# Bias rows from four product-and-sum passes and two matmuls, and C's sums in another order

## What was changed

Eight passes of bias times power become four, for powers 1 to 4. GpSimd multiplies their sums by binomial factors, which it wrote into a small tile at the start, in two sets, and TensorE takes the first set against the identity and the second against the fourth power of R (whose products with the first four powers are powers 5 to 8). The sums of C are added in other places of VectorE's order: add_fr(0) before lt_low(2), five terms before x0T_low(0), two between the two x0T_low passes. The filler run after the second product of R has one matmul in place of five, and both transposes of x0 stand ahead of l2_last(0).

```diff
@@ -38,10 +38,10 @@
 GIANT = STEPS // 2
 
 WARM_UP = 22
-FILL_R = (5, 5, 5)
+FILL_R = (5, 5, 1)
 
 FR_READ = (4, 14)
-C_COMPLETE = (28, 36)
+C_COMPLETE = (26, 36)
 
 
 def shell_blocks(t_count):
@@ -100,7 +100,8 @@
 
         C = sb("C", [P, 2, GIANT, P])
         C_hi, C_lo = pair("C", [P, 2, GIANT, P])
-        b_products, b_powers, b_rowsT = sb("b_products", [P, STEPS, P]), sb("b_powers", [P, STEPS]), sb("b_rowsT", [STEPS, P])
+        b_products, b_powers, b_scaled = sb("b_products", [P, GIANT, P]), sb("b_powers", [P, GIANT]), sb("b_scaled", [P, 2, GIANT])
+        binomials, b_rowsT = sb("binomials", [P, 2, GIANT]), sb("b_rowsT", [GIANT, 2, P])
         G = sb("G", [P, GIANT, 2, P])
         B = sb("B", [P, T, GIANT * P])
 
@@ -147,8 +148,9 @@
         
         d_set, wTd_set, R_done, R_set, FR_done = (sem(n) for n in ("d_set", "wTd_set", "R_done", "R_set", "FR_done"))
         C_chain, C_hi_set, C_lo_set = (sem(n) for n in ("C_chain", "C_hi_set", "C_lo_set"))
-        b_powers_set, b_rowsT_done, b_rowsT_set, b_kept_set, G_set, B_set = (
-            sem(n) for n in ("b_powers_set", "b_rowsT_done", "b_rowsT_set", "b_kept_set", "G_set", "B_set"))
+        binomials_set, b_powers_set, b_scaled_set = (sem(n) for n in ("binomials_set", "b_powers_set", "b_scaled_set"))
+        b_rowsT_done, b_rowsT_set, b_kept_set, G_set, B_set = (
+            sem(n) for n in ("b_rowsT_done", "b_rowsT_set", "b_kept_set", "G_set", "B_set"))
 
         ln_chain, std_set, centered_set, normed1_set, x0_hi_set, x0_lo_set = (
             sem(n) for n in ("ln_chain", "std_set", "centered_set", "normed1_set", "x0_hi_set", "x0_lo_set"))
@@ -160,7 +162,7 @@
         step_done, S_set, S_hi_set, S_lo_set = sem("step_done"), sem("S_set"), sem("S_hi_set"), sem("S_lo_set")
         y_set, stored = sem("y_set"), sem("stored")
 
-        b_kept = nc.dram_tensor("b_kept", [STEPS, P], F32, kind="Internal").ap()
+        b_kept = nc.dram_tensor("b_kept", [2, GIANT, P], F32, kind="Internal").ap()
 
         block = ctx.enter_context(nc.Block())
 
@@ -177,9 +179,9 @@
                 sp.dma_start(xs[:, b], x_rows[b]).then_inc(x_in[b], 16)
             sp.dma_start(b_rows[:], fc_b.partition_broadcast(P)).then_inc(b_in, 16)
             sp.wait_ge(b_rowsT_set, 1)
-            sp.dma_start(b_kept, b_rowsT[:]).then_inc(b_kept_set, 16)
+            sp.dma_start(b_kept.rearrange("h i d -> i h d"), b_rowsT[:]).then_inc(b_kept_set, 16)
             sp.wait_ge(b_kept_set, 16)
-            sp.dma_start(G[:], b_kept.rearrange("j d -> (j d)").partition_broadcast(P)
+            sp.dma_start(G[:], b_kept.rearrange("h i d -> (h i d)").partition_broadcast(P)
                          .rearrange("p (j o d) -> p j o d", o=2, j=GIANT)).then_inc(G_set, 16)
             for t in range(T):
                 sp.wait_ge(y_set, t + 1)
@@ -194,6 +196,10 @@
                                     pattern=[[-1, P]], channel_multiplier=1).then_inc(ident_set, 1)
             pool.wait_ge(ident_set, 1)
             nc.gpsimd.tensor_scalar(dt_ident[:], ident[:], DT, None, ALU.mult).then_inc(dt_ident_set, 1)
+
+            for j in range(1, STEPS + 1):
+                ins = nc.gpsimd.memset(binomials[:, (j - 1) // GIANT, (j - 1) % GIANT:(j - 1) % GIANT + 1], float(comb(STEPS, j)))
+            ins.then_inc(binomials_set, 1)
 
             pool.wait_ge(gate_set, 1)
             for s in range(T):
@@ -222,6 +228,11 @@
             pool.wait_ge(ln_chain, 10)
             nc.gpsimd.tensor_tensor(rstd[:], newton[:], rstd0[:], ALU.mult).then_inc(ln_chain, 1)
 
+            pool.wait_ge(binomials_set, 1)
+            pool.wait_ge(b_powers_set, GIANT)
+            nc.gpsimd.tensor_tensor(b_scaled[:], b_powers[:].rearrange("p (o i) -> p o i", o=1).to_broadcast([P, 2, GIANT]),
+                                    binomials[:], ALU.mult).then_inc(b_scaled_set, 1)
+
             for t in range(T):
                 pool.wait_ge(q_set, NB * (t + 1))
                 nc.gpsimd.tensor_tensor(xq[:, t], q[:, t, :, GIANT - 1, :], xs[:, :, t, :], ALU.add).then_inc(xq_set, 1)
@@ -291,6 +302,11 @@
 
                 act.wait_ge(S_set, T * s + t + 1)
                 nc.scalar.activation(S_hi[(s + 1) % 2][:, t], S[:, t], ACT.Copy).then_inc(S_hi_set, 1)
+
+            def b_rows_whole():
+
+                act.wait_ge(b_rowsT_done, 1)
+                nc.scalar.activation(b_rowsT[:], ps_b[0:GIANT, 0:2 * P], ACT.Copy).then_inc(b_rowsT_set, 1)
 
             l_column(0)
             act.wait_ge(R_done, 3)
@@ -319,8 +335,7 @@
                     act.wait_ge(ln_chain, 11)
                 ins = nc.scalar.activation(normed[:, 1, t, :], centered[:, t, :], ACT.Copy, scale=rstd[:, T + t:T + t + 1])
             ins.then_inc(normed1_set, 1)
-            act.wait_ge(b_rowsT_done, 1)
-            nc.scalar.activation(b_rowsT[:], ps_b[0:STEPS, 0:P], ACT.Copy).then_inc(b_rowsT_set, 1)
+            b_rows_whole()
             x0T_whole(0)
             x0T_high(0)
             x0T_whole(1)
@@ -436,9 +451,11 @@
 
             def b_power_rows():
 
-                pe.wait_ge(b_powers_set, STEPS)
+                pe.wait_ge(b_scaled_set, 1)
                 pe.wait_ge(C_chain, FR_READ[0])
-                nc.tensor.transpose(ps_b[0:STEPS, 0:P], b_powers[:], ident[:]).then_inc(b_rowsT_done, 1)
+                nc.tensor.matmul(ps_b[0:GIANT, 0:P], b_scaled[:, 0, :], ident[:], start=True, stop=True)
+                nc.tensor.matmul(ps_b[0:GIANT, P:2 * P], b_scaled[:, 1, :], R[:, GIANT, :], start=True,
+                                 stop=True).then_inc(b_rowsT_done, 1)
 
             def q_of_x0(n):
 
@@ -515,8 +532,8 @@
             fr(1)
             b_power_rows()
             transpose_x0(0)
+            transpose_x0(1)
             l2_last(0)
-            transpose_x0(1)
             l2_last(1)
             l2_last(2)
             l2_last(3)
@@ -670,9 +687,9 @@
             def b_times_r(lo, hi):
 
                 dve.wait_ge(b_in, 16)
-                dve.wait_ge(R_set, 4 if hi > GIANT else 3)
+                dve.wait_ge(R_set, 3)
                 for j in range(lo, hi + 1):
-                    nc.vector.scalar_tensor_tensor(b_products[:, j - 1, :], R[:, j, :], float(comb(STEPS, j)), b_rows[:], ALU.mult,
+                    nc.vector.scalar_tensor_tensor(b_products[:, j - 1, :], R[:, j, :], 1.0, b_rows[:], ALU.mult,
                                                    ALU.mult, accum_out=b_powers[:, j - 1:j]).then_inc(b_powers_set, 1)
 
             def add_fr(n):
@@ -713,21 +730,22 @@
             make_l(3)
             dve.wait_ge(dt_ident_set, 1)
             dve.wait_ge(R_set, 3)
-            b_times_r(1, 3)
+            add_fr(0)
             lt_low(2)
             l_low(2)
             dve.wait_ge(std_set, 1)
             nc.vector.reciprocal(rstd0[:], std[:]).then_inc(ln_chain, 1)
-            b_times_r(4, STEPS)
+            b_times_r(1, GIANT)
             lt_low(3)
-            add_fr(0)
             dve.wait_ge(ln_chain, 11)
             normalize(0)
             l_low(3)
             dve.wait_ge(R_set, 4)
-            add_c(in_turn(r_terms(0, 2), r_terms(1, 2), r_terms(3, 2)))
+            add_c(in_turn(r_terms(0, 2), r_terms(1, 2), r_terms(2, 2)))
             add_fr(1)
+            add_c(in_turn(r_terms(4, 7), r_terms(0, 4)[2:]))
             x0T_low(0)
+            add_c(r_terms(0, 5)[4:] + r_terms(6, 7))
             x0T_low(1)
             x0_low(0)
             x0_low(1)
@@ -740,9 +758,9 @@
             first_s_low(1)
             l2_low(3)
             z_low(0)
-            add_c(in_turn(r_terms(2, 7), r_terms(0, 7)[2:], r_terms(4, 7), r_terms(6, 7)))
+            add_c(in_turn(r_terms(2, 7)[2:], r_terms(0, 7)[5:]))
             assert max(last_of_k[k] for k in range(0, STEPS, 2)) == C_COMPLETE[0]
-            add_c(in_turn(r_terms(1, 7)[2:4], r_terms(3, 4)[2:]))
+            add_c(in_turn(r_terms(1, 7)[2:4], r_terms(3, 4)))
             dve.wait_ge(C_hi_set, 1)
             lo_part(C_lo[:, 0], C[:, 0], C_hi[:, 0]).then_inc(C_lo_set, 1)
             z_low(1)
```

## What the kernel has to compute

```python
h = relu(layernorm(x))                        # x: 16 x 512 x 128, in the code x0
x0 = h
h = h @ fc_in_w.T + fc_in_b
w_eff = (w * clip(d, 0, 1)) @ w.T
for _ in range(8):                            # dt = 1/8
    f = sigmoid(alpha)[:, None] * 0.5 * (adj @ h - h) + h @ w_eff - h + x0
    h = h + dt * f
out = x + h
```

## The kernel as it stood

| what | value |
|---|---|
| median of 3 runs | 70.35 us (70.34 to 70.45) |
| the profiled execution: its own time | 70.17 us |
| its span, from first to last instruction | 68.0 us |
| TensorE busy | 64.3 us (95%), 402 instructions |
| VectorE busy | 50.3 us (74%), 147 instructions |
| ScalarE busy | 27.1 us (40%) |
| GpSimd busy | 9.4 us (14%) |
| VectorE, terms of C from R and C (L666) | 25 in 5.3 us busy |
| the chain of waits that ended last | PE 95%, DVE 1% |
| granted TensorE clock | 1.0 of full speed in every slice |
| ScalarE's copy of the third product of R ends; TensorE's next product of R starts | 7.22; 7.36 us |
| the five fillers ahead of transpose_l(0), start to next start | 6.62 to 6.92 us |
| four transposes of x0 that wait for nothing, start to next start | 21.26 to 21.62 us |
| GpSimd's last pass for rstd ends | 17.73 us |

### Its profile

The page is one execution under the profiler, slowest core; times in us unless marked ns, Lnnn a source line. Parts: engine busy times, 40 slices in busy tenths (PEclk is TensorE's granted clock), DMA queues, the critical chain, the costliest instruction groups (busy, mean ns, idle before and its releaser), DMA issues.

```text
span 68.0 us, 1142 instructions; the slowest of 8 cores (67.6 to 68.0 us)
## 1 busy us (share of the span) xinstructions
PE 64.3 (95%) x402; PEld 56.0 (82%) x402; DVE 50.3 (74%) x147; ACT 27.1 (40%) x61; POOL 9.4 (14%) x27
## 2 busy tenths in 40 slices
PE   4999999999999999999999999999999999999940
PEld 4987668878848898889999878887999999999930
DVE  0328598996999999999999939999763941880440
ACT  5752687946938985910333000222022520540000
POOL 4280000485300000000000002424120000000000
PEclk9999999999999999999999999999999999999999
DMA  0959970000000472000000000000000000000062
GB/s 0 165 132 295 259 217 13 0 10 0 5 0 2 89 171 53 0 0 0 0 10 0 0 0 0 0 0 0 0 0 0 0 10 0 0 0 0 14 208 86
DMA packets 2181, 2.96 MB, mean 43 GB/s; under 512 B 248, under 2 KB 1536, under 8 KB 2176
## 3 DMA queue, kind: packets, MB, share of 16 engines
q1 hardware_dynamic: 2176, 2.89, 16.6%
HBM read 2.36 MB, written 0.53 MB: 43 GB/s over the span
## 4 chain that ended last, share of the span: by engine, by line
PE 95%; DVE 1%; issue 0%
PE ps_acc L349 11%; PE ps_acc L350 11%; PE ps_acc L351 11%; PE ps_acc L355 6%; PE ps_tp L350 6%; PE ps_tp L351 6%; PE ps_tp L349 6%; PE ps_st L351 4%; PE ps_st L349 4%; PE ps_st L350 4%; PE ps_acc L391 4%; PE ps_acc L399 4%; PE ps_acc L396 4%; PE ps_tp L360 4%; PE ps_tp L434 3%; PE ps_st L383 3%
## 5 line engine op out<-in xcount | busy, mean ns | idle before, releaser
L293 ACT ACTIVATE S_hi<-S 128x256 fp32r<-128x256 f32 x12 | 5.0, 418 | 18.7 <-DVE S L642 18.7
L349 PE MATMUL ps_acc<-S_hi,L2T_hi 128*128 128x256 f32 x32 | 9.1, 283 | 0.0
L350 PE MATMUL ps_acc<-S_lo,L2T_hi 128*128 128x256 f32 x32 | 9.0, 281 | 0.0
L351 PE MATMUL ps_acc<-S_hi,L2T_lo 128*128 128x256 f32 x32 | 9.0, 281 | 0.0
L543 DVE TENSOR_TENSOR S_lo<-S,S_hi 128x256 fp32r<-128x256 f32 (+1 forms) x14 | 6.9, 507 | 0.3 <-ACT S_hi L293 0.2
L227 POOL TENSOR_TENSOR xq<-q,xs 128x256 f32<-128x256 f32 x4 | 3.0, 738 | 29.1 <-DVE q L632 29.1
L350 PEld LDWEIGHTS ps_acc<-S_lo,L2T_hi 128*128 128x128 f32 x32 | 6.0, 188 | 0.0
L349 PEld LDWEIGHTS ps_acc<-S_hi,L2T_hi 128*128 128x128 f32 x32 | 6.0, 188 | 0.0
L351 PEld LDWEIGHTS ps_acc<-S_hi,L2T_lo 128*128 128x128 f32 x32 | 6.0, 188 | 0.0
L355 PE MATMUL ps_acc<-warm 128*128 128x128 bf16 x37 | 4.5, 301 | 1.0 <-DVE warm L685 1.0
L666 DVE SCALAR_TENSOR_TENSOR C<-R,C 128x128 f32<-128x128 f32 x25 | 5.3, 283 | 0.0
(11 more groups left out here) (146 smaller groups left out, 164.6 us busy)
## 6 DMA issues: line engine op xcount, KB each, us to landing
xs<-x_rows SPq DMA_DIRECT2D x2, 256.0 KB, 5.9
G<-b_kept SPq DMA_DIRECT2D x1, 512.0 KB, 5.1
out<-y SPq DMA_DIRECT2D x4, 128.0 KB, 1.8
adj_sb<-adj_shell SPq DMA_DIRECT2D x1, 320.0 KB, 5.9
adj_sb<-adj_column SPq DMA_DIRECT2D x1, 256.0 KB, 4.4
adj_sb<-adj_row SPq DMA_DIRECT2D x1, 192.0 KB, 4.3
adj_sb<-adj_shell SPq DMA_DIRECT2D x1, 192.0 KB, 5.8
mats<-matrices SPq DMA_DIRECT2D x1, 128.0 KB, 4.3
```

What stands on the lines that cost most here:

```text
L293: nc.scalar.activation(S_hi[(s + 1) % 2][:, t], S[:, t], ACT.Copy).then_inc(S_hi_set, 1)
L349: nc.tensor.matmul(o, a[0], b[0], start=start, stop=False)
L350: nc.tensor.matmul(o, a[0], b[1], start=False, stop=False)
L351: return nc.tensor.matmul(o, a[1], b[0], start=False, stop=stop)
```

## Expected

TensorE was taken to bound the kernel, its matmuls following at their own pitch. The terms -0.33 - 0.08 - 0.08 + 0.23 = -0.26 us took 70.35 to 70.1 us, range 69.85 to 70.35 in 8 of 10 cases.

## On the chip

The edit saved 1.5% of the run time.

| | before | after |
|---|---|---|
| median | 70.38 us | 69.37 us (69.30 and 69.44) |
| ratio | 1 | 0.9845, interval 0.9808 to 0.9882 |
| span of the slowest core | 68.0 us in the profiled execution (70.17 us) | 67.5 and 67.6 us |
| time less that span | 2.17 us | 1.80 and 1.84 us |

In some executions of most kernels here, two of the changed kernel's four among them, one core ends 1 to 2 us behind all others, and all medians and ratios of this document leave those out; the profiled execution of the changed kernel is one of them (70.97 us, core 0), so its rows are read on core 7, beside core 7 of before.

A forecast was written before the change was run, and what follows sets the result against it.

The forecast's parts named there:

- TensorE sets the end: Whole kernel: chain of waits 95% TensorE; a change is worth only what it takes from TensorE's stream or a wait in it.
- A wait of 0.33 us ahead of the last L squared product: TensorE's wait for VectorE's L_lo pass goes, as normalize(0) starts about 0.8 us sooner: -0.33 us.
- a switch of 0.08: At the last L squared product, one switch from transposes to products less on TensorE: -0.08 us.
- Two f32 matmuls: TensorE, in place of the row transposition: two matmuls cost 0.43 us, the transposition 0.20, so 0.23 us more.
- Four fillers fewer: After R's second product: about 0.08 us comes free of the 0.24 that four take, since ScalarE's copy is also needed.
- Seven C terms ahead of x0_low(0): VectorE, 0.21 us each: x0_low(0) ends at 25.1 us, just in time for Z products starting near 25.2.
- The rival by which they would delay Z: VectorE wins nothing at normalize(0), Z products start 0.5 us later, 70.85 us; slower by over 0.2% had chance 0.08.

## Looking back

### Why the prediction was wrong

It forecast 70.1 us, faster by 0.26, and the direction was right; the time fell by 1.0 to 1.1 us. The main cause of the measured outcome is the place of the tiles that TensorE reads. The bias part's smaller tiles moved x0, Z and the split states down by 1,472 bytes, which against a grid of 128 or 256 bytes is the same as 64 bytes up. The kernel before, with its tiles moved so and nothing else changed, ran at 0.9906 of its time, 0.66 us less; the changed kernel with the old addresses put back lost 0.6 us of the gain (0.9928 for 0.9845). The second part is beyond the slowest core's span: 2.16 us became 1.80, 0.36 us, and ten tiny instructions more on VectorE brought all of it back (2.16) although they stood where VectorE was idle. Those two make 1.0 of the 1.0 to 1.1 us. What was forecast, the work and the waits on TensorE ahead of Z, came to little: with the old addresses the changed kernel's slowest span was 68.37 us in the mean, for 68.48.

Step by step:

- *TensorE sets the end, its matmuls follow one another at their own pitch, and a change is worth only what it takes from its stream or from a wait in it.* The first part held: 95% of the chain is TensorE before and 91% after. The rest is the step that failed. It took each product's pitch as given and the time outside the span as fixed. Neither had a term in the sum. A product of the first giant step cost 118.5 ns before and 114 after, with the same shapes and no wait; the stage went from 5.69 to 5.47 us, the Z products from 5.67 to 5.59, and the three last giant steps from 17.02 to 16.90 us on most cores, 16.33 on two of eight.
- *A wait of 0.33 us ahead of the last L squared product goes, and a switch of 0.08.* The wait went: L_lo, the low part of L that the product needs, was ready at 18.86 us, the product began at 20.56. Of the two reasons given, four product passes fewer there and the first sums of C made earlier, the second carried it: between VectorE's reciprocal and normalize(0) only one pass had gone (five became four), and the four sums, 0.8 us, stood in the earlier place of three passes. normalize(0) started 0.97 us sooner, for 0.8 forecast. The switch went too: from that product to the first state's products 2.85 us for 2.94 without the transposes. But the eight transposes, taken at 0.36 us for each four, took 0.85, not 0.72.
- *Two f32 matmuls cost 0.43 us where one transposition cost 0.20.* They took 0.53 (19.18 to 19.71), and began 0.95 us after fr(1), the last product of R ahead of the bias rows, where the transposition began 0.85 after it: 0.43 us more, not 0.23. And the 0.20 held a wait: with the order alone changed, the transposition took 0.11 on five cores, and in the old kernel the transposes behind it started only some 0.05 us after normalize(0) ended (19.79 and 19.74). With this term mis-sized, the stretch from fr(1) to the first Z product, forecast to shrink by 0.18, grew from 6.75 to 6.88 us on core 7. Over the eight cores it was 6.75 to 7.06 us before and 6.88 or 6.89 after: the wait for normalize(0) in the old kernel differs by core, and the changed kernel has none. In another execution with the old order and all eight passes, that of the kernel before with its split states moved by 64 bytes, the stretch reached 7.71 us. So the removed wait can be worth more than the 0.33 us that one core showed; what it is worth on the slowest core in the median of many executions was not measured by itself.
- *Four fillers fewer bring 0.08 us.* With all five put back the kernel stood at 0.9833 of before, the changed kernel at 0.9845, no difference clear of the noise. The third product of R did come 0.09 us sooner, but the one behind it started 0.09 us later after it, so the gain was gone before the first product for L squared.
- *Seven C terms ahead of x0_low(0), just in time.* They were in time with a full microsecond to spare: the first x0_low pass ended near 24.1 us (two passes from 23.46, 1.28 us), the Z products began at 25.11. The rival by which they would delay Z did not come about. Where VectorE keeps all eight passes and only the order changes, Z does wait for x0_low, by 0.16 to 0.20 us on four of eight cores.

One behaviour of the chip blurs all this: cores with the same program leave the start at different times. In the kernel before fr(1) started between 18.15 and 18.74 us; R's second product took 1.02 us there on core 7 from its start to the next, and 0.54 on core 7 of the changed kernel, both with a granted clock of 1.00 in the rows. On core 0 of the changed kernel, 1.4 us behind all others at the end, that product took 1.01 us and R's third 1.71, for 0.96 on core 7. The Trainium skill, "TensorE: Matmul & The Clock Gate", section "What's actually happening", has it that the same kernel starts with a different number of slow matmuls from run to run. The two paces of that product fit this, from core to core; the granted clock of 1.00 beside both does not show it. The slowest core's time hides gains of a tenth of a microsecond in this spread.

Open: why the last three giant steps are at 16.33 us on some cores and at 16.90 on others with one program; what it is beyond the span that goes with VectorE's instructions; and how the new order's gain inside the span splits up. With the order alone the slowest span fell by 0.41 us in the mean (0.14 more beyond it); with the four passes and two matmuls as well, at the old addresses, by 0.11.

### What to carry to other kernels

A diff that resizes or removes a tile moves every tile declared behind it; before you credit a change with its time, run the old kernel with the new addresses, and look whether stages that the diff does not touch have another pitch. Where TensorE streams without a wait, the way its operands lie is worth a try of its own: a shift of 64 bytes took 4% off the first giant step (5.69 to 5.45 us), though the time of that kernel, 0.997 of before, did not fall by more than the noise. A wait that one core of one execution shows is read on all cores before it is given a price: here TensorE's wait for one VectorE pass ran from nearly nothing to 0.7 us with the same order of work. And compare the time with the span: in a kernel of 70 us half a per cent can lie outside it.

### What the runs showed of the hardware

- A product of 128 by 256 with an fp32r moving operand at the old place cost 118.5 ns (5.69 us for 48); with the operand moved by 1,472 bytes down or by 64 up it cost 114 ns (5.47 and 5.45 us). In the last three giant steps the quick place gave 114 ns on some cores (16.33 us for 143 distances) and 118 on the others (16.90), the slow place 119 (17.02), or 120 on one to three cores of eight (17.19). Where the moved tile is the stationary one (x0, 24 products of 512 columns) it was 5.67 us against 5.59.
- The time beyond the slowest core's span: 2.16 us (2.10 to 2.22 in 35 executions) with 147 VectorE instructions in the profile, 1.79 (1.74 to 1.87 in 18) with 139, 2.16 with 149. With 147 in another order, which the code gives two waits fewer, 2.02. It did not follow the addresses (2.14) nor the four fillers on TensorE (1.79 with and without).
